# One fused transformer kernel: attention's first units and last batch issued in another order, and the shared expert's first weights loaded earlier, to a new place

**Profiler page.** The page is one execution under the profiler, slowest core; times in us unless marked ns, Lnnn a source line. Parts: engine busy times, 40 slices in busy tenths (PEclk is TensorE's granted clock), DMA queues, the critical chain, the costliest instruction groups (busy, mean ns, idle before and its releaser), DMA issues.

```text
span 1035.1 us, 15904 instructions
## 1 busy us (share of the span) xinstructions
PE 1002.7 (97%) x5535; PEld 791.1 (76%) x5558; DVE 675.6 (65%) x1211; ACT 633.1 (61%) x952; POOL 352.5 (34%) x516
## 2 busy tenths in 40 slices
PE   9999999999999999997999789999999999999996
PEld 6888888885555555676877668888888999999996
DVE  6857555448999898676666734768723666666662
ACT  6776788737999898966657535221203566666662
POOL 1023223035555552145255325200010144555542
PEclk9999999999999999999999989999999999999999
DMA  6693676520200000301222324302053588888863
GB/s 226 246 331 113 183 203 185 159 65 27 88 22 21 22 21 2 123 1 51 95 77 63 112 65 133 114 30 62 21 180 120 189 235 227 241 248 245 234 157 46
DMA packets 48674, 128.96 MB, mean 125 GB/s; under 512 B 6369, under 2 KB 6369, under 8 KB 47841
## 3 DMA queue, kind: packets, MB, share of 16 engines
q1 hardware_dynamic: 37584, 99.54, 28.7%
q0 software_dynamic: 10448, 27.53, 11.5%
q10 hardware_dynamic: 576, 1.05, 0.3%
HBM read 99.79 MB, written 28.31 MB: 124 GB/s over the span
## 4 chain that ended last, share of the span: by engine, by line
PE 66%; DVE 3%; ACT 3%; POOL 2%; issue 1%; DMA 0%; DVEq 0%; ACTq 0%; POOLq 0%
PE bank L60 15%; PE bank L61 15%; PE bank L62 15%; PE bank L1639 9%; PE bank L1660 5%; PE bank L2563 1%; PE bank L1651 1%; PE bank L1735 1%; PE bank L1669 1%; DMA s_raw<-in_sw_up 0%; PE bank L1713 0%; PE bank L2550 0%; POOL a_q_first L1175 0%; PE bank L1714 0%; PE bank L2533 0%
## 5 line engine op out<-in xcount | busy, mean ns | idle before, releaser
L1639 PE MATMUL bank<-w,f_qT 128*128 128x512 bf16 x496 | 115.9, 379 | 2.0 <-DVE f_h L1938 0.9
L2385 POOL DMA_INDIRECT out<-e_y,scatter_idx x32 | 69.0, 2156 | 109.7 <-ACT e_y L2492 100.0
L1639 PEld LDWEIGHTS bank<-w,f_qT 128*128 128x128 bf16 x512 | 48.6, 98 | 51.6 <-issue 1.3
L2368 POOL DMA_INDIRECT e_xg<-xn_rows,gather_idx x32 | 32.1, 1004 | 163.1 <-DVE gather_idx L2771 97.5
L2423 ACT ACTIVATE s_m_h<-s_mid 128x512 fp32r<-128x512 f32 (+1 forms) x24 | 15.2, 632 | 105.2 <-DVE s_mid L2781 58.4
L1660 PE MATMUL bank<-w,f_q2T 128*128 128x512 bf16 x249 | 57.3, 379 | 1.4 <-ACT f_q2T L1321 1.0
L2889 DVE TENSOR_TENSOR e_mid<-bank,e_sil 128x256 f32<-128x256 f32 (+1 forms) x47 | 19.8, 420 | 59.2 <-ACT e_sil L2462 51.8
L60 PE MATMUL bank<-e_xT_h,e_wg_h 128*128 128x256 f32 (+1 forms) x192 | 55.1, 287 | 0.0
L1938 DVE SCALAR_TENSOR_TENSOR f_h<-bank,f_columns,f_sg 128x512 f32<-128x512 f32 x64 | 47.9, 749 | 11.1 <-PE bank L1639 6.2
L61 PE MATMUL bank<-e_xT_l,e_wu_h 128*128 128x256 f32 (+1 forms) x192 | 54.1, 282 | 0.0
L62 PE MATMUL bank<-e_xT_h,e_wu_l 128*128 128x256 f32 (+1 forms) x192 | 54.0, 281 | 0.0
(11 more groups left out here) (473 smaller groups left out, 3294.1 us busy)
## 6 DMA issues: line engine op xcount, KB each, us to landing
wraw<-in_wffn SPq DMA_DIRECT2D x48, 512.0 KB, 4.2
e_raw_g<-in_ew_gate SPq DMA_DIRECT2D x16, 704.0 KB
e_raw_u<-in_ew_up SPq DMA_DIRECT2D x16, 704.0 KB
e_raw_d<-in_ew_down SPq DMA_DIRECT2D x16, 512.0 KB
sorted_y<-e_y SPq DMA_DIRECT2D x19, 256.0 KB, 4.1
x_rows<-rows SPq DMA_DIRECT2D x16, 256.0 KB, 2.0
xn_rows<-a_work SPq DMA_DIRECT2D x16, 256.0 KB, 2.0
s_raw<-x_rows SPq DMA_DIRECT2D x16, 256.0 KB, 2.7
```

Source lines behind the costliest of these rows:

```text
L1639: ins = pe.matmul(bank[c % 2][:, :], qT[t % 2][:, k * P:(k + 1) * P], w_gv(k, col + c * 512), start=(k == 0), stop=(k == KD - 1))
L2368: gp.indirect_dma_start(xg[t][u][:, :], None, g.xn_dram, bass.IndirectOffsetOnAxis(g.gather_idx[:, slot:slot + 1], 0)).then_inc(e_arrived[ ...
L2385: gp.indirect_dma_start(io["out"], bass.IndirectOffsetOnAxis(g.scatter_idx[:, slot:slot + 1], 0), e_y[t][u][:, :], None, compute_op=ALU.ad ...
```

**Starting point.**

- time, median of 3 runs: 1033.89 us
- profiled execution, time: 1037.16 us
- profiled execution, span: 1035.1 us
- PE (TensorE matmul) busy: 1002.7 us, 97% of the span
- DVE (VectorE) busy: 675.6 us, 65%
- ACT (ScalarE) busy: 633.1 us, 61%
- POOL (GpSimd) busy: 352.5 us, 34%
- chain that ended last: PE: 66% of the span
- busiest DMA queue: 28.7% of 16 engines' span

**Reference program.**

```python
# attention: L1_xattn, 16 heads of 32; kv_summary and k_sum come from ctx_2048
q = phi(query @ Wq.T)                      # phi(x) = x + 1 if x > 0 else exp(x)
gate = sigmoid(query @ Wg.T + bg)
z = 1.0 / (einsum('bhld,bhd->bhl', q, k_sum)[..., None] + EPS)
attn = einsum('bhld,bhde->bhle', q, kv_summary) * z
out = attn * gate @ Wo.T
x = x + out
# experts: L1_ffn on layernorm(x); 16 routed experts, top 4, and one shared expert of width 704
scores = softmax(h @ gate_w.T)
shared = silu(h @ sw_gate) * (h @ sw_up) @ sw_down
```

**Patch.**

- `phi(2)` and `phi(3)` write to the two buffers `a_xn` (`e_of`), which are idle then, in place of the two buffers `e` that units 0 and 1 hold. ScalarE does `tanh(0)` ahead of `phi(3)`.
- GpSimd does `low_attended(0)` ahead of `low_query(3)`, and in later units `row_scale` ahead of `low_query(n + 3)`. ScalarE does `a_normalise(before)` ahead of `split_q(n + 3)`, and VectorE does `a_statistics` ahead of `phi(n + 3)`.
- The split of the projection's weights `wo` moves: on ScalarE into units 0 and 1, on VectorE from all in unit 1 to halves in units 1 and 2. The router's weights follow a unit later.
- In the last batch, `a_split_x(10)` and `a_split_x(11)` change places with other work, and TensorE does the shared expert's first product (`expand(0, 0, (1,))`) before `a_turn_x(11)`, and `route_batch(2)` after the second one.
- Pieces 0 and 1 of the shared expert's weights are loaded at step 8 in place of step 11, to the place that the second pair of split weights takes later, and are split in unit 13. Pieces 2 to 4 are loaded at step 11, and 2 and 3 are split in unit 15.
- In the feed-forward block one packing on GpSimd and one copy on ScalarE move a few instructions later.

No arithmetic is added or left out. The diff, without the hunks for the feed-forward block's copy and those that only put `e_of(n)` for `e[n % 2]`:

```diff
@@ -1054,6 +1054,9 @@
             b, c = unit(n)
             return a_q[b % 2][:, c, 0, :], a_q[b % 2][:, c, 1, :]
 
+        def e_of(n):
+            return a_xn[n - 2] if n in (2, 3) else e[n % 2][:, :]
+
         def out_of(s):
             return g.bank[4] if s >= EARLY and s % 2 else g.bank[5]
 
@@ -1062,7 +1065,7 @@
             def _(sp):
                 front["sync"](sp)
                 shared = stage["sync"](sp)
-                pieces_loaded = {n: () for n in range(TT)} | {11: (0, 1, 2), 12: (3, 4), 13: (5, 6), 14: (7, 8), 15: (9,)}
+                pieces_loaded = {n: () for n in range(TT)} | {8: (0, 1), 11: (2, 3, 4), 12: (5,), 13: (6, 7), 14: (8,), 15: (9,)}
 
                 def summaries(b):
                     for whole, mine in ((summ_top, UPPER), (summ_bottom, LOWER)):
@@ -1097,6 +1100,8 @@
                         summaries(s // 4 + 1)
                     sp.wait_ge(x3_ready, s + 1)
                     sp.dma_start(g.x3_dram[tokens(s), :], g.rows[:, s, :]).then_inc(x3_out if s < EARLY else x3_late, 16)
+                    if s == 8:
+                        sp.wait_ge(feature_in, CT + TT)
                     for n in pieces_loaded[s]:
                         shared["load_piece"](n)
                     sp.wait_ge(xn_ready, TT + s + 1)
...
@@ -1198,9 +1203,6 @@
                         steps2(i - 1)
                     if i and have(i + 2):
                         scales(i + 2)
-                    if i == 1:
-                        gp.wait_ge(summ_ready, 1)
-                        pack_summary(gp, c_packed, c_summ, packed_part)
                     if i and have(i + 2):
                         largest(i + 2)
                     if i == TT + 1:
@@ -1211,6 +1213,9 @@
                         after(i - 2)
                     if i and have(i + 2):
                         steps(i + 2)
+                    if i == 1:
+                        gp.wait_ge(summ_ready, 1)
+                        pack_summary(gp, c_packed, c_summ, packed_part)
 
                 def low_attended(n):
                     gp.wait_ge(aT_hi, n + 1)
@@ -1228,8 +1233,7 @@
                     gp.wait_ge(arstd_ready, 2 * s + 2)
 
                 gp.wait_ge(shift2_ready, TT)
-                for n in range(2, KD):
-                    low_query(n)
+                low_query(2)
                 for n in range(TT):
                     b, c = unit(n)
                     before, then = 4 * (b - 1), 4 * (b + 1)
@@ -1242,26 +1246,29 @@
                     if 0 < b < B - 1 and c == 3:
                         low_query(then + 1)
                     if n == TT - 1:
-                        shared["split_w"](0)
-                        shared["split_w"](1)
+                        shared["split_w"](2)
+                        shared["split_w"](3)
                     low_attended(n)
-                    if 1 <= n <= KD:
-                        low_query(n + KD - 1)
                     if b and c == 0:
                         row_scale(before)
                     if b and c == 1:
                         row_scale(before + 2)
+                    if n <= KD:
+                        low_query(n + KD - 1)
                     if 0 < b < B - 1 and c >= 2:
                         low_query(then + 2 * (c - 2))
-                shared["split_w"](2)
+                    if n == TT - 3:
+                        shared["split_w"](0)
+                        shared["split_w"](1)
+                shared["split_w"](4)
                 row_scale(EARLY)
-                shared["split_w"](3)
+                shared["split_w"](5)
                 row_scale(EARLY + 1)
                 row_scale(EARLY + 2)
                 row_scale(EARLY + 3)
                 gp.wait_ge(x3_out, 16 * EARLY)
                 shared["clear"]()
-                for n in range(4, shared_pieces):
+                for n in range(6, shared_pieces):
                     shared["split_w"](n)
                 for u in range(2):
                     gp.wait_ge(xn_out[u], 8 * TT)
...
@@ -1344,22 +1351,24 @@
 
                 def phi(n):
                     act.wait_ge(feature_in, CT + n + 1)
-                    if n >= 2:
-                        act.wait_ge(feature_lo, CT + n - 1)
-                    act.activation(e[n % 2][:, :], q_of(n)[:, :], ACT.Relu, scale=-1.0).then_inc(neg_ready, 1)
+                    if n >= KD:
+                        act.wait_ge(feature_lo, CT + (n - 1 if n > KD + 1 else n - 3))
+                    act.activation(e_of(n), q_of(n)[:, :], ACT.Relu, scale=-1.0).then_inc(neg_ready, 1)
                     act.wait_ge(neg_ready, CT + n + 1)
-                    act.activation(e[n % 2][:, :], e[n % 2][:, :], ACT.Exp, scale=-1.0).then_inc(exp_ready, 1)
+                    act.activation(e_of(n), e_of(n), ACT.Exp, scale=-1.0).then_inc(exp_ready, 1)
 
                 def split_q(n):
                     b, c = unit(n)
                     act.wait_ge(feature_ready, CT + n + 1)
                     if n == KD:
+                        act.wait_ge(w_lo, FIRST[2])
+                    if n == KD + 2:
                         act.wait_ge(w_lo, FIRST["r"])
                     if b >= 2 and c == 0:
                         act.wait_ge(ao_ready, 4 * (b - 1))
                     first, second = two(n)
-                    act.activation(first[UPPER, :], e[n % 2][UPPER, :], ACT.Copy)
-                    act.activation(second[LOWER, :], e[n % 2][LOWER, :], ACT.Copy).then_inc(feature_hi, 1)
+                    act.activation(first[UPPER, :], e_of(n)[UPPER, :], ACT.Copy)
+                    act.activation(second[LOWER, :], e_of(n)[LOWER, :], ACT.Copy).then_inc(feature_hi, 1)
 
                 def tanh(n):
                     act.wait_ge(gate_ready, n + 1)
...
@@ -1483,10 +1492,10 @@
                 split_x(TT - 2)
                 split_q(1)
                 phi(2)
-                phi(3)
                 act.wait_ge(bias_in, 16)
                 act.activation(bg_half[:, :], bg_raw[:, :], ACT.Copy, scale=0.5).then_inc(bias_half, 1)
                 tanh(0)
+                phi(3)
                 for n in range(TT):
                     b, c = unit(n)
                     before, then = 4 * (b - 1), 4 * (b + 1)
@@ -1499,18 +1508,14 @@
                     if n == 0:
                         split_q(2)
                         split_q(3)
-                        normalise(TT - 1)
                     if n == TT - 1:
+                        shared["split_w"](2)
+                        shared["split_w"](3)
                         a_split_x(EARLY - 1)
                     if late:
                         split_q(n + KD - 1)
                     if early:
                         phi(n + KD - 1)
-                    if n == 1:
-                        for k in range(KD):
-                            split_w(2, k)
-                        act.wait_ge(r_in, 16)
-                        act.activation(r_hl[:, :, 0:E1], r_raw[:, :, :], ACT.Copy).then_inc(w_hi, 1)
                     if n == 2:
                         split_x(TT - 1)
                     if b and c == 1:
@@ -1520,7 +1525,7 @@
                         a_normalise(before + 3)
                         if then < TT:
                             phi(then)
-                            a_split_x(before + 2)
+                        a_split_x(before + 2)
                     if 0 < b < B - 1 and c == 3:
                         split_q(then + 1)
                         phi(then + 2)
@@ -1528,38 +1533,42 @@
                         turned_logits(b - 2)
                     if b > 1 and c == 1:
                         batch_logits(b - 2)
-                    if n == TT - 1:
-                        shared["split_w"](0)
-                        shared["split_w"](1)
                     split_att(n)
                     if 0 < b < B - 1 and c == 2:
                         split_q(then)
                     if n + 1 < TT:
                         tanh(n + 1)
-                    if n == TT - 2:
-                        a_split_x(EARLY - 2)
+                    if b and c == 0:
+                        a_normalise(before)
                     if early:
                         split_q(n + KD - 1)
-                    if b and c == 0:
-                        a_normalise(before)
+                    if n == 0:
+                        normalise(TT - 1)
+                    if n < 2:
+                        split_w(2, 2 * n)
+                        split_w(2, 2 * n + 1)
+                    if n == 2:
+                        act.wait_ge(r_in, 16)
+                        act.activation(r_hl[:, :, 0:E1], r_raw[:, :, :], ACT.Copy).then_inc(w_hi, 1)
                     if b and c == 1:
                         a_normalise(before + 2)
                     if 0 < b < B - 1 and c == 2:
                         phi(then + 1)
                     if 0 < b < B - 1 and c == 3:
                         split_q(then + 2)
-                turned_logits(B - 2)
+                    if n == TT - 3:
```

(52 more changed lines are left out.)

**Forecast.** The prediction took TensorE to bound the kernel where the change acts: 17.4 us of waits plus 4 of slow matmuls less 6 of new waits gave 15 us, or 1019 us, range 1011 to 1028.

**Effect.** The kernel after takes 1016.64 us (median of 4 runs, 1015.39 to 1017.36), the one before 1034.33 us in the same rounds (4 runs, 1033.76 to 1035.24).

The account below looks back on a forecast made before the run.

Parts of the forecast that it names:

- Waits that go: TensorE, 424 to 650 us: four groups of waits for other engines' results would all be met, together 17.4 us.
- turns for normalised rows: Two turns of x on TensorE wait for the normalised rows; said to cost 5.4 us, to be won.
- gates for the tanh: Three gates on TensorE wait for the tanh; said to cost 4.7 us, to be won.
- the first shared product for its split weights: Last batch: the shared expert's first product waits 3.9 us for split weights; early weights let it fill another wait.
- the turn of tile 11 for a split: Last batch: TensorE's turn of tile 11 waits 3.4 us for the split of tile 10; to be won.
- what is won early stays won: All gaps lie on TensorE's own path and what follows is TensorE-bound too, so gains are kept; no separate size.
- Slow matmuls: Behind each long gap the granted clock is low; at most 6.9 us lost, 4 taken as matmul time won.
- New waits: 6 us not won: project(0) waits 1 to 2 us, the last batch 3 to 4 for unit 15's division or pieces.
- The way to the other side: Unit 13's loads and splits delay the last two units' chain, so the projection waits longer: 1037 us; slower, chance 0.05.

**Why the prediction was right.**

**What the main cause is.** The change takes TensorE's waits out of a stretch of 211.5 us in which its matmuls otherwise follow each other without a gap, and with them the slow matmuls behind the waits. Between the first query matmul and the router's last tile the trace shrinks from 211.5 to 191.1 us; its waits fall from 17.9 to 3.9 us (14.0 us) and the remaining 6.5 us are matmuls at the lower clock. By medians the kernel went from 1034.33 to 1016.64 us, 17.7 less, of which 14.0 us of waits leave 3.7 for the slow matmuls.

**Waits that go, 17.4 us.** The prediction named four groups of waits: turns for normalised rows 5.4 us, gates for the tanh 4.7, the first shared product for its split weights 3.9, the turn of tile 11 for a split 3.4. All four were met. In the trace after, the gates wait 0.8 us and the other three are gone; the only wait for a split of x that is left, 0.3 us, is the router's.

**Both halves pay, and nearly add.** With only the first units' order changed the kernel took 1026.65 us, with only the last batch and the early pieces 1023.88, each against 1035.3 in the same rounds: 8.65 and 11.4 us, 20.1 together against 17.7 for the whole. That what is won early stays won was right: with the first half alone the later waits still stood at 3.9 and 3.4 us and had not grown. A third, 2.7 us, even fell to 0.9, which is probably the overlap; why it fell is open.

**Slow matmuls, taken as 4 us.** Right in kind, and as near in size as the runs can tell. With the waits kept and 55 needless matmuls put into five of them, the clock stayed at its full level in the four stretches around them, and the kernel was 4.1 us faster by medians and 6.3 by trace (2.8 to 6.4 by the ratio's interval) though it did more. The change itself gives 6.5 us by its two traces and 3.7 by medians.

**New waits, taken as 6 us.** This is the term that was off. At `project(0)` 1 to 2 us were forecast and 1.3 came, though between traces of the same code that wait ran from nothing to 1.4 us; 0.8 more came at the first attend of batch 1, where the summaries land late. In the last batch 3 to 4 us were forecast for the division of unit 15 or for weight pieces, and 0.6 us came. With the 0.8 us at the gates that makes 3.5 us. TensorE came to the attend of unit 15 7.7 us sooner than before and to the projection behind it 16.2 us sooner, where the prediction said some 12, and still did not wait there for unit 15's division. It was a near thing, for GpSimd ended the last part of it at 589.40 us and the projection started at 589.73, GpSimd and TensorE in the trace after:

```profile
588.12 1.28 POOL L1223 TENSOR_TENSOR a_q_second<-a_work,a_q_second 128x512 fp32r<-128x512 f32 x1
```
```profile
589.73 0.40 PE L60 MATMUL bank<-a_wo_h,a_q_second 128*128 128x512 f32 x1
```

In between stood the router's batch, 1.9 us of matmuls, which the change puts right there. The prediction had no number for this, so that no wait came at this place is in part luck.

**The sum.** It was 17.4 + 4 - 6 = 15.4 us. By medians the same terms are 17.4 + 3.7 - 3.5 = 17.6, so the new waits alone account for the miss; by the two traces they are 17.4 + 6.5 - 3.5 = 20.4, and the slow matmuls were set too low as well. Which of the two holds is open. The profiled execution of before, from which the terms were read, was itself 2.8 us slower than its median, and outside this stretch its trace is not longer than those of the other kernels, which speaks for the first.

**The early pieces are needed for their split, not for their load.** With TensorE's new order but the pieces loaded and split as before, the kernel took 1025.65 us: one wait of 7.2 us stood where there had been 3.4 and 3.9. With the early load but the split in unit 15 it took 1026.88 us and waited the same 7.2. With the early pieces but TensorE's old order it took 1022.82 us. Against 1026.65 us with only the first units changed, the order alone brings 1 us by medians, which is inside the intervals, and nothing by trace (143.15 us from the first turn of projected rows to the router's last tile, against 143.05); the early split alone brings 3 to 4 us (139.50); together they bring 9 to 11 (132.20). Most of the last batch's gain exists only with both.

**Not all parts of the change earn something.** The prediction laid the 2.5 us gap ahead of unit 4's gate to two things, VectorE's four splits of wo in one unit and GpSimd's two low_query in a row. With the splits of wo in one unit again the kernel took 1015.55 us, no slower; the gate there waits 1.7 us, and the wait for the summaries behind it goes. With the two low_query in a row again it took 1016.89 us, and the gates of units 3 and 4 waited 0.75 and 0.67 us. So neither alone brings the whole gap back, and which of the parts ended it was not isolated. Two other parts do show in the traces: with the tanh of unit 0 and the two buffers put back the gate of unit 1 waits 1.7 us again (1017.88 us), and with statistics, row scale and normalise behind the query work again the first turn waits 2.9 us (1018.60 us). The intervals of all four overlap that of the kernel after; only the waits in the traces tell them apart. The part in the feed-forward block was not tested by itself.

**The way to the other side** was a chain of tanh, division and split held up by the early load and splits of unit 13. TensorE has no wait between 476 and 584 us of the trace after, so it did not occur; GpSimd had stood idle for 1.5 us when those splits came to it.

**What to carry to other kernels.**

Price a wait of the limiting engine from the rows on both sides of it: its own length, and how many of the instructions behind it start further apart than usual; here the second part was a fifth of the gain by medians and a third by trace. Take several traces for that, since the second part comes and goes between executions. When work is put in to fill a wait, follow its own inputs back to the last engine that touches them: the order on TensorE, the load and the split had to move together, and each alone was worth 4 us or less of ten. An idle slot of VectorE is only a slot for an operation with two inputs in SBUF if GpSimd is idle too: two splits moved into 1.6 us of idle time took 3.45.

**What the runs showed of the hardware that was not expected.**

The clock behind a wait. In before, the waits of 2.5, 2.7, 3.4 with 3.9, and 2.7 us are each followed by matmuls that start 0.43 us apart (1.2 GHz) in place of 0.23 (2.4 GHz), and filling them with matmuls kept the clock at 1.00. But the length of the wait alone does not decide: behind a wait of 2.02 us the clock stayed at 1.00 in before and was 0.76 over 7 us in the kernel with the needless matmuls, where this wait was not filled. With only the last batch changed, one wait of 2.5 us stands in the first row below and another of 2.9 us in the second; the third row is of the kernel with TensorE's old order, around two waits of 0.7 and 1.4 us that in after (0.8 and 1.3 us) left the clock at 1.00. Of the other kernels with such a pair of waits there, two had 0.79 (0.8 and 1.2 us; 1.2 and 0.9) and one 1.00 (0.5 and 1.5):

```profile
471.00:478.00 7.00, 4.46 (x20) 3.40 (x19) 5.81 (x10) 5.65 (x10) 4.52 (x4) 1.00 0.53 150
490.00:497.00 7.00, 4.10 (x14) 3.19 (x13) 4.80 (x10) 3.39 (x6) 2.89 (x5) 0.76 0.28 102
```
```profile
474.00:482.00 8.00, 6.62 (x22) 5.07 (x23) 5.96 (x11) 5.39 (x9) 4.48 (x4) 0.79 0.00 1
```

The Trainium skill, "TensorE: Matmul & The Clock Gate", Part 1, says that the low clock is the resting state and activity releases it, with starts 426.7 ns apart for 512 columns in the low state and 215.7 in the high one. The traces agree with the first number (0.43 us) and lie a little above the second (0.227 us).

VectorE beside GpSimd. The same division of two tensors in SBUF (128x512) takes VectorE 1.47 us in unit 0, with GpSimd at work, and 0.69 us in unit 1, with GpSimd idle:

```profile
450.18 1.47 DVE L2028 TENSOR_TENSOR a_work<-a_th,a_work 128x512 f32<-128x512 f32 x1
...
457.68 0.69 DVE L2028 TENSOR_TENSOR a_work<-a_th,a_work 128x512 f32<-128x512 f32 x1
```

Two subtractions of the same kind took 2.38 us in the kernel after, with one GpSimd operation and the start of a second beside them, and 3.45 us with two beside them, when they had been moved into VectorE's idle time. Operations of the same time that read a PSUM bank were not stretched: 0.67 to 0.69 us for the weighing of unit 2, during a GpSimd operation from 460.92 to 462.55 us. The Trainium skill, "GPSIMD Engine Reference", section 1, says that GpSimd's SBUF interfaces are shared with VectorE and that instructions with two SBUF inputs contend; the traces agree.

Scatter ahead of the change. The kernels with the same instructions up to there (all but before and the one with needless matmuls) reached the first query matmul at 425.6 to 429.4 us of the span, a scatter that is more than several of the differences looked at; hence the comparison between marks and not from the start.
